# A fused cross-attention and mixture-of-experts kernel: shifts leave VectorE, copies come to it, and the order of three queues is rewritten

## The chip, the cores and the metric

One Trainium2 chip, 8 cores, each of which does one batch element of the same program. The metric is the device time of one launch in microseconds, by the slowest core.

## The reference

```python
x = x + cross_attention(layernorm(x), ctx, ctx, mask)   # 16 heads of 8, S = 256, D = 128
x = x + moe(layernorm(x))
# moe: scores = sigmoid(x @ router.T); best 2 of 4 groups (by the sum of their best two), then best 4 of 16
#      experts; their scores divided by their sum, times 2.5, are the combine weights
#      routed = sum over experts of weight * (silu(x @ gate.T) * (x @ up.T)) @ down.T    (I = 64)
#      shared = the same with one expert of 128 hidden features, unweighted
```

x and ctx are 8 x 256 x 128 in fp32. The second LayerNorm's scale 1/std is applied after the projections, since it commutes with them.

## The kernel before

Each engine's program is written out by hand as a list of steps, and semaphores are the only link between the engines; the order of a list is the order in which that engine works. A core holds its 256 tokens as TT = 2 tiles of 128.

Attention. A *unit* u (0 to 15) is a pair of heads of a tile, four units are a *quad* (0 to 3), quads 0 and 1 belong to tile 0. TensorE's scores(q) writes the four banks ps_s of a quad, and waits until the maxima of the quad before are done. VectorE's maxima(u) (L889) adds the mask, writes the sum to sco in SBUF and takes the maximum of each row, two instructions a unit. shift(u) subtracts the maximum from sco; SHIFT_ON says on which engine: P is GpSimd with both heads in one instruction (L304), D VectorE (L897), A ScalarE with one instruction a head (L708), S one head on ScalarE and one on GpSimd. turn(u) on TensorE (L446) transposes the shifted scores, four 128x128 in fp32, into one of two banks ps_t; it waits for the exponentials of u - 2. exps(u) on ScalarE (L718) writes prob. weigh(q, n) (L461) multiplies half a quad by the values and by a column of ones, 16 matmuls into ps_o; its first half waits for keep_o(q - 1), which copies ps_o to o_raw (ScalarE L724, the last one VectorE L903). turn_o(q) transposes o_raw into ps_chain, over_sums(q) on VectorE (L910, L912) divides by the sums. For a tile then follow turn_back, keep_o_t (ScalarE), project_o (L486) and residual (VectorE, L921).

Between. variance2 and centre2 (L939) are the second LayerNorm's, rsqrt2 (GpSimd, L310) its 1/std. turn_x(t) transposes the centred tile; keep_x2 (ScalarE) makes its rounded part x2_high, low_x2 (VectorE, L948) the remainder. route(t) (L495, L496) multiplies both by the router, in fp32, into ps_chain; tanh(t) (L742) follows after idle_silu (L677) has loaded ScalarE's second table. routing(t, step) is the selection of experts on VectorE, 13 small steps of at most 20 columns, L966 (sig), L967 (sc), L971 (pair_max) to L1006, between which other work is placed.

Experts. The gate and up weights are split in a rounded part, high_weights(p) (ScalarE, L737), and the remainder, low_weights(p) (GpSimd, L322), in five parts: p = 0 the shared expert with 256 columns, p = 1 to 4 with 512 columns. gate_up(i), i = 5 t + p, is three matmuls (high x high, low x high, high x low; L522, L523, L526) into the banks ps_s[0], ps_s[1], ps_s[2], ps_t[0] in turn; for tile 0 it waits for both parts of its weights. silu(i), hidden(i), a multiplication by the combine weights (weigh_hidden, GpSimd L330 or VectorE L1043), turn_hidden, keep_hidden and project_down (L561) follow, and result stores a tile.

GpSimd's list before, as far as it is touched (TensorE's and ScalarE's are in the diff with their context):

```python
shift(0); shift(1); shift(2); low_weights(0); shift(4); shift(6); low_weights(1)
shift(8); shift(10); low_weights(2); shift(12); shift(14); low_weights(3)
rsqrt2(0); low_weights(4); rsqrt2(1); weigh_hidden(2)
```

The queue of SyncE loads x, then the middle block (mask, w_v, w_o, biases, router), gate and up weights in two halves, and the down weights; ScalarE's queue loads the front block.

Of the kernel before, what the change touches and what calls it, by code (L numbers as in the profile page):

```python
# [46 lines left out]
HEADS_ON = {"P": {"P": (0, 1)}, "A": {"A": (0, 1)}, "D": {"D": (0, 1)}, "S": {"A": (0,), "P": (1,)}, "T": {"D": (0,), "P": (1,)},  # L47
            "U": {"A": (0,), "D": (1,)}}
SHIFT_ON = "SPPDPAPDPAPDPAPD"
# [53 lines left out]
def gate_up_of(p):  # L103

    return slice(chunks_of(p).start * 2 * P, chunks_of(p).stop * 2 * P)
# [4 lines left out]
GATE_UP_HALVES = slice(0, gate_up_of(SECOND_LOAD).start), slice(gate_up_of(SECOND_LOAD).start, 2 * HIDDEN)  # L110
# [12 lines left out]
MIDDLE, MIDDLE_N = columns(mask=TT * S, w_v=D, b_v=D, b_o=D, w_o=D, router=E, b_e=E)  # L123


def build(nc, x, front, middle, w_gate_up, w_down, out):
# [5 lines left out]
    with es:  # L132
# [13 lines left out]
        gate_up_t, down_t = sb("gate_up_t", [P, 2 * HIDDEN]), sb("down_t", [P, NC, D])  # L146
# [4 lines left out]
        wo_t, router_t, b_e = mid_sb[:, MIDDLE["w_o"]], mid_sb[:, MIDDLE["router"]], mid_sb[:, MIDDLE["b_e"]]  # L151
# [40 lines left out]
        gate_up_high, gate_up_low = sb("gate_up_high", [P, 2 * HIDDEN], f32r), sb("gate_up_low", [P, 2 * HIDDEN], f32r)  # L192
# [46 lines left out]
        logits_done, r_tanh_ready = sem("logits_done"), sem("r_tanh_ready")  # L239
# [41 lines left out]
        def _(pool):  # L281
# [18 lines left out]
            def shift(u):  # L300
                heads = shifted_heads("P", u)
                at = slice(heads[0], heads[-1] + 1)
                pool.wait_ge(maxed, maxed_before(u, heads[-1]))
                nc.gpsimd.tensor_tensor(sco[:, u, at], sco[:, u, at], mx[:, u, at].unsqueeze(2).to_broadcast([P, len(heads), S]),  # L304
                                        ALU.subtract).then_inc(shifted["P"], 1)
# [30 lines left out]
            shift(2)  # L336
            low_weights(0)
            shift(4)
            shift(6)
            low_weights(1)  # L340
            shift(8)
            shift(10)
            low_weights(2)
            shift(12)
            shift(14)
            low_weights(3)
            rsqrt2(0)
# [8 lines left out]
        def _(pe):  # L356
# [135 lines left out]
            def route(t):  # L492

                pe.wait_ge(x2_low_ready, t + 1)
                nc.tensor.matmul(ps_chain[t][:, 0:E], x2_high[:, t, :].bitcast(f32), router_t, start=True, stop=False)  # L495
                nc.tensor.matmul(ps_chain[t][:, 0:E], x2_low[:, t, :].bitcast(f32), router_t, start=False, stop=True)\  # L496
                    .then_inc(logits_done, 1)

            def gate_up(i):
                t, p = divmod(i, PARTS)  # L500
                n = 2 * len(chunks_of(p)) * P
                if t == 0:
                    pe.wait_ge(weights_high, p + 1)
                    pe.wait_ge(weights_low, p + 1)
                if i < 3:

                    pe.wait_ge(maxed, maxed_quads(QUADS))
                elif i == 3:

                    pe.wait_ge(exps_done, UNITS - 1)  # L510
                else:

                    pe.wait_ge(hid_ready, i - 2 if i == STAGES - 1 else i - 3)
                if p == 0:
                    pe.wait_ge(x2_high_ready, t + 1)
                cols = gate_up_of(p)
# [32 lines left out]
            def project_down(i):  # L549
                t, p = divmod(i, PARTS)  # L550
                if i == 0:
                    pe.wait_ge(down_loaded, 16)
                if p == 0:

                    pe.wait_ge(r_tanh_ready, t + 1)
# [41 lines left out]
            turn_o(0)  # L597
            turn(6)
            turn(7)
            weigh(1, 0)  # L600
            weigh(1, 1)
# [3 lines left out]
            turn_o(1)  # L605
            turn(10)
            turn(11)
            turn_back(0)
            weigh(2, 0)
            project_o(0)  # L610
            weigh(2, 1)
            turn(12)
            turn(13)
            turn(14)
            turn_o(2)
            turn(15)
# [3 lines left out]
            route(0)  # L620
            turn_o(3)
            gate_up(0)
# [11 lines left out]
            route(1)  # L634
# [23 lines left out]
        def _(act):  # L658
# [53 lines left out]
            def exps(u):  # L712
                act.wait_ge(turned, u + 1)
                mine = len(shifted_heads("A", u))

                for at, sign in ((slice(0, mine), -1.0), (slice(mine, 2), 1.0)):
                    if at.start < at.stop:
                        last = nc.scalar.activation(prob[:, u, at].rearrange("p n k s -> p (n k s)"),  # L718
                                                    ps_t[u % 2][:, at.start * S:at.stop * S], ACT.Exp, scale=sign)
                last.then_inc(exps_done, 1)  # L720

            def keep_o(q):
                act.wait_ge(weighted, q + 1)
                nc.scalar.copy(o_raw[:, q].rearrange("p n s -> p (n s)"), ps_o[:, 0:2 * P]).then_inc(o_kept, 1)  # L724
# [103 lines left out]
        def _(dve):  # L828
# [246 lines left out]
            shift(3)  # L1075
# [6 lines left out]
            shift(7)  # L1082
            over_sums(0)
# [118 lines left out]
```

## Time and profile before

| what | us |
|---|---|
| median of 2 runs | 49.53 (both 49.53) |
| the profiled execution | 49.92 |
| its span on the slowest core | 47.8 |
| busy: TensorE, VectorE, ScalarE, GpSimd | 40.5, 34.0, 30.8, 24.0 |

The span goes from the first to the last instruction of core 0; the rest of the 49.92 lies around it. The other cores' spans are 46.3 to 47.7, and TensorE's granted clock is 0.996 or more on every core. L12 is line 12 of the kernel before. PE is TensorE, DVE VectorE, ACT ScalarE, POOL GpSimd; matmul ends are modelled, so that neighbours overlap by some 0.1 us, and so do instructions of ScalarE.

### The profile page before, as it was taken

What the parts mean: (1) busy time and instruction counts of PE and PEld (TensorE: products, weight loads), DVE (VectorE), ACT (ScalarE), POOL (GpSimd) and SP (SyncE); (2) the same over time, 40 slices, a digit from 0 to 9 for tenths busy, and PEclk for the clock granted to TensorE, in tenths of its full rate; (3) what the DMA queues carried; (4) which work ended last, traced back from release to release, by engine and by line L of the source; (5) the groups of instructions that cost most, each with busy time, mean ns of one, the idle gap of its engine ahead of it and who ended that gap; (6) DMA issues with size and microseconds to landing.
All of it is one profiled execution on the core that took longest, in us unless ns stands there. A gap on an engine that the chain in (4) does not pass through costs nothing.

```text
span 47.8 us, 1157 instructions; the slowest of 8 cores (46.3 to 47.8 us)
## 1 busy us (share of the span) xinstructions
PE 40.5 (85%) x383; PEld 31.0 (65%) x383; DVE 34.0 (71%) x169; ACT 30.8 (64%) x75; POOL 24.0 (50%) x36
## 2 busy tenths in 40 slices
PE   2999499495899899979989799999969999979900
PEld 1334168374978578657947577878849789959700
DVE  1008635329999999999999995389996998985020
ACT  0897339008589999997996899933669286084100
POOL 3991500234984979879987989500247000470000
PEclk9999999999999999999999999999999999999999
DMA  0380179899930000000000000000000000001001
GB/s 0 63 249 19 14 195 328 194 291 364 399 151 0 21 0 0 0 0 0 0 14 0 0 0 0 0 7 0 0 0 0 14 0 0 0 0 52 3 0 55
DMA packets 1157, 2.90 MB, mean 61 GB/s; under 512 B 128, under 2 KB 512, under 8 KB 1152
## 3 DMA queue, kind: packets, MB, share of 16 engines
q1 hardware_dynamic: 1008, 2.57, 17.6%
q10 hardware_dynamic: 144, 0.26, 1.7%
q8 instruction: 3, 0.05, 0.4%
q14 instruction: 2, 0.02, 0.1%
HBM read 2.70 MB, written 0.13 MB: 59 GB/s over the span
## 4 chain that ended last, share of the span: by engine, by line
PE 37%; DMA 18%; ACT 16%; DVE 12%; POOL 6%; issue 5%; DVEq 0%; ACTq 0%
DMA mid_sb<-middle 11%; PE ps_t L446 8%; ACT prob L718 8%; DMA x_in<-x 6%; POOL sco L304 4%; PE ps_s L561 4%; PE ps_c L561 4%; PE ps_s L430 3%; DVE sco L889 2%; PE ps_o L546 2%; PE ps_s L526 2%; PE ps_t L546 2%; PE ps_s L522 2%; PE ps_s L523 2%; ACT gate_up_high L737 2%
## 5 line engine op out<-in xcount | busy, mean ns | idle before, releaser
L889 DVE CUSTOM_DVE_ANT_0 sco<-ps_s,mid_sb 128x256 f32<-128x256 f32 x32 | 11.4, 417 | 1.6 <-PE ps_s L430 1.6
L304 POOL TENSOR_TENSOR sco<-sco,mx 128x512 f32<-128x512 f32 (+1 forms) x9 | 8.9, 994 | 2.9 <-DVE mx L889 2.7
L446 PE MATMUL ps_t<-ident,sco 128*128 128x128 f32 x64 | 8.9, 277 | 1.2 <-ACT sco L708 0.7
L718 ACT ACTIVATE prob<-ps_t 128x512 f32<-128x512 f32 (+1 forms) x17 | 9.0, 571 | 1.2 <-PE ps_t L446 1.0
L446 PEld LDWEIGHTS ps_t<-ident,sco 128*128 128x128 f32 x64 | 7.0, 141 | 2.4 <-POOL sco L304 1.2
L322 POOL TENSOR_TENSOR gate_up_low<-gate_up_t,gate_up_high 128x512 fp32r<-128x512 f32 (+1 forms) x5 | 7.2, 1445 | 0.9 <-ACT gate_up_high L737 0.9
L461 PE MATMUL ps_o<-prob,v_ext 128*32 128x128 f32 x128 | 4.9, 278 | 0.3 <-ACT prob L718 0.3
L330 POOL TENSOR_TENSOR hid_w<-hid,e_w 128x256 f32<-128x256 f32 x4 | 2.6, 674 | 5.1 <-DVE hid L1019 5.1
L361 PE MATMUL ps_s<-zeros 128*128 128x512 bf16 (+1 forms) x12 | 4.3, 503 | 0.9 <-POOL zeros L282 0.9
L708 ACT ACTIVATE sco<-sco,mx 128x256 f32<-128x256 f32 x7 | 3.3, 508 | 2.6 <-DVE mx L889 2.6
L749 ACT ACTIVATE g_act<-ps_s,rstd 128x256 f32<-128x256 f32 (+1 forms) x8 | 3.5, 451 | 2.1 <-PE ps_s L526 2.1
L461 PEld LDWEIGHTS ps_o<-prob,v_ext 128*32 128x32 f32 x128 | 3.0, 109 | 1.6 <-ACT prob L718 0.9
L897 DVE TENSOR_TENSOR sco<-sco,mx 128x512 f32<-128x512 f32 x4 | 3.9, 973 | 0.1
L522 PE MATMUL ps_s<-gate_up_high,x_high 128*128 128x512 f32 (+1 forms) x9 | 3.6, 399 | 0.0
L361 PEld LDWEIGHTS ps_s<-zeros 128*128 128x128 bf16 x12 | 1.5, 128 | 3.0 <-issue 1.9
L526 PE MATMUL ps_s<-gate_up_high,x_low 128*128 128x512 f32 (+1 forms) x9 | 3.2, 356 | 0.0
L310 POOL TENSOR_TENSOR rstd<-var,neg_half 128x1 f32<-128x1 f32 x2 | 1.1, 554 | 4.1 <-DVE var L933 4.1
L523 PE MATMUL ps_s<-gate_up_low,x_high 128*128 128x512 f32 (+1 forms) x9 | 3.1, 342 | 0.0
L737 ACT CAST gate_up_high<-gate_up_t 128x512 fp32r<-128x512 f32 (+1 forms) x5 | 2.9, 575 | 0.0
L315 POOL TENSOR_TENSOR x_bias<-x_in,mid_sb 128x256 f32<-128x256 f32 x1 | 0.7, 725 | 3.8 <-DMA mid_sb<-middle 3.8
L889 DVE DVE_READ_ACCUMULATOR2_ANT mx<- 128x1 f32 x32 | 2.6, 81 | 0.0
L561 PEld LDWEIGHTS ps_c<-down_t,hid_t 128*128 128x128 f32 x18 | 2.4, 191 | 0.2
(163 smaller groups left out, 92.1 us busy)
## 6 DMA issues: line engine op xcount, KB each, us to landing
gate_up_t<-w_gate_up SPq DMA_DIRECT2D x1, 768.0 KB, 8.7
down_t<-w_down SPq DMA_DIRECT2D x1, 576.0 KB, 9.7
mid_sb<-middle SPq DMA_DIRECT2D x1, 528.0 KB, 5.5
gate_up_t<-w_gate_up SPq DMA_DIRECT2D x1, 384.0 KB, 7.4
front_sb<-front ACTq DMA_DIRECT2D x1, 257.0 KB, 3.3
x_in<-x SPq DMA_DIRECT2D x1, 128.0 KB, 2.9
out<-y_sb SPq DMA_DIRECT2D x2, 64.0 KB, 1.5
```

The source lines that it names most:

```text
L304: nc.gpsimd.tensor_tensor(sco[:, u, at], sco[:, u, at], mx[:, u, at].unsqueeze(2).to_broadcast([P, len(heads), S]), ALU.subtract).then_inc ...
L322: nc.gpsimd.tensor_tensor(gate_up_low[:, cols], gate_up_t[:, cols], gate_up_high[:, cols].bitcast(f32), ALU.subtract).then_inc(weights_low, 1)
L361: nc.tensor.matmul(bank[:, 0:cols], zeros[:].to_broadcast([P, P]), zeros[:].to_broadcast([P, cols]), start=True, stop=True)
L446: last = nc.tensor.transpose(ps_t[u % 2][:, at:at + P], sco[:, u, n, k * P:(k + 1) * P], ident[:])
L461: last = nc.tensor.matmul(ps_o[r * ROWS:(r + 1) * ROWS, n * P:(n + 1) * P], v_ext[:, k, g * PER_QUAD + r, :], prob[:, first + r // 2, r % ...
L522: nc.tensor.matmul(out, x2_high[:, t, :], gate_up_high[:, cols], start=True, stop=False)
L523: nc.tensor.matmul(out, x2_high[:, t, :], gate_up_low[:, cols], start=False, stop=False)
L526: last = nc.tensor.matmul(out, x2_low[:, t, :], gate_up_high[:, cols], start=False, stop=True)
L561: last = nc.tensor.matmul(ps_down[t][min(p, 1)], hid_t[:, t, c, :], down_t[:, c, :], start=(c < 2), stop=(c == 0 or c == NC - 1))
L718: last = nc.scalar.activation(prob[:, u, at].rearrange("p n k s -> p (n k s)"), ps_t[u % 2][:, at.start * S:at.stop * S], ACT.Exp, scale=sign)
L889: nc.vector.tensor_tensor_reduce(out=sco[:, u, m, :], in0=ps_s[r][:, n * S:(n + 1) * S], in1=mask_sb[:, t, :], scale=1.0, scalar=LOWEST, o ...
L897: nc.vector.tensor_tensor(sco[:, u, at], sco[:, u, at], mx[:, u, at].unsqueeze(2).to_broadcast([P, len(heads), S]), ALU.subtract).then_inc ...
```

## The change

1. Shifts: SHIFT_ON changes so that VectorE has only one head of unit 15. Of the odd units 3 to 13 one head goes to ScalarE and one to GpSimd. All engines now compute maximum minus score, so that an exponential of a unit is always one instruction with scale -1.
2. keep_o(0) to (2) move from ScalarE to VectorE, and so does the rounded part of x for tile 0 (high_x2).
3. turn_o(q) moves between the two halves of weigh(q + 1). On TensorE turn_back(0), project_o(0) and turn_o(2) come later among the turns.
4. On ScalarE high_weights(1) and (4) come earlier, and keep_o_t(0) comes behind shift(15) and exps(13).
5. On GpSimd low_weights(1) to (4) move behind the last shift.
6. The router's 16 columns become part of the shared gate_up (272 columns in place of 256): route(t) goes, and tanh reads the logits from gate_up's bank. gate_up(4) and gate_up(9), which write those banks again, wait for the tanh; project_down no longer does. The 16 columns move from the middle load to the first gate_up load.

```diff
-SHIFT_ON = "SPPDPAPDPAPDPAPD"
+SHIFT_ON = "SPPSPSPSPSPSPSPU"        # U: {"A": (0,), "D": (1,)}
...
+GATE_UP_N = 2 * HIDDEN + E
+        def logits_of(t):
+            return gate_up_banks[t * PARTS % 4][:, 2 * P:2 * P + E]
...
 # gpsimd
             shift(0)
             shift(1)
             shift(2)
+            shift(3)
             low_weights(0)
             shift(4)
+            shift(5)
             shift(6)
+            shift(7)
+            shift(8)
+            shift(9)
+            shift(10)
+            shift(11)
+            shift(12)
+            shift(13)
+            shift(14)
             low_weights(1)
-            shift(8)
-            shift(10)
+            rsqrt2(0)
             low_weights(2)
-            shift(12)
-            shift(14)
             low_weights(3)
-            rsqrt2(0)
             low_weights(4)
             rsqrt2(1)
...
 # tensor: in gate_up(i)
+                if i >= 4 and (i - 4) % PARTS == 0:
+                    pe.wait_ge(r_tanh_ready, (i - 4) // PARTS + 1)
...
             scores(2)
-            turn_o(0)
             turn(6)
             turn(7)
             weigh(1, 0)
+            turn_o(0)
             weigh(1, 1)
             turn(8)
             turn(9)
             scores(3)
-            turn_o(1)
             turn(10)
             turn(11)
-            turn_back(0)
             weigh(2, 0)
-            project_o(0)
+            turn_o(1)
             weigh(2, 1)
             turn(12)
+            turn_back(0)
             turn(13)
+            project_o(0)
             turn(14)
+            turn(15)
             turn_o(2)
-            turn(15)
             turn_x(0)
             weigh(3, 0)
             weigh(3, 1)
-            route(0)
+            gate_up(0)
             turn_o(3)
-            gate_up(0)
             gate_up(1)
...
             gate_up(5)
-            route(1)
...
 # scalar
             exps(1)
+            shift(3)
             high_weights(0)
             exps(2)
+            high_weights(1)
             exps(3)
             shift(5)
-            high_weights(1)
-            keep_o(0)
             exps(4)
             exps(5)
+            shift(7)
             high_weights(2)
             exps(6)
             exps(7)
             shift(9)
-            keep_o(1)
             exps(8)
             exps(9)
+            shift(11)
             high_weights(3)
             exps(10)
             exps(11)
+            high_weights(4)
+            shift(13)
+            exps(12)
+            shift(15)
+            exps(13)
             keep_o_t(0)
-            shift(13)
-            keep_o(2)
-            exps(12)
-            exps(13)
-            high_weights(4)
             exps(14)
             exps(15)
-            keep_x2(0)
             idle_silu()
...
 # vector
             maxima(3)
-            shift(3)
             values()
...
             maxima(7)
-            shift(7)
-            over_sums(0)
+            keep_o(0)
             maxima(8)
...
             maxima(11)
-            shift(11)
-            over_sums(1)
+            over_sums(0)
+            keep_o(1)
             maxima(12)
             maxima(13)
+            over_sums(1)
             maxima(14)
-            residual(0)
             maxima(15)
             shift(15)
+            residual(0)
             variance2(0, 0)
+            keep_o(2)
             variance2(0, 1)
             centre2(0)
             variance2(0, 2)
             over_sums(2)
+            high_x2(0)
             low_x2(0)
             half_rstd(0)
-            keep_last_o()
+            keep_o(3)
```

## Rows read from the trace of the kernel before

**Rows 1.** The page's chain that ended last, by engine.

```profile
PE 37%; DMA 18%; ACT 16%; DVE 12%; POOL 6%; issue 5%; DVEq 0%; ACTq 0%
```

**Rows 2.** That chain in order of time: start us, us, what.

```profile
18.00 0.45 PE ps_s L430 x8
...
34.76 0.44 DVE hid_w L1043
...
36.16 0.13 PE ps_s L495 x2
36.29 0.22 PE ps_s L496 x2
```

**Rows 3.** Groups by line and form: xcount | busy us, mean ns | idle before.

```profile
L889 DVE CUSTOM_DVE_ANT_0 sco<-ps_s,mid_sb 128x256 f32<-128x256 f32 x32 | 11.4, 417 | 1.6 <-PE ps_s L430 1.6
...
L304 POOL TENSOR_TENSOR sco<-sco,mx 128x512 f32<-128x512 f32 x8 | 8.3, 1042 | 1.4 <-DVE mx L889 1.3
L718 ACT ACTIVATE prob<-ps_t 128x512 f32<-128x512 f32 x15 | 8.3, 597 | 0.7 <-PE ps_t L446 0.5
...
L897 DVE TENSOR_TENSOR sco<-sco,mx 128x512 f32<-128x512 f32 x4 | 3.9, 973 | 0.1
L708 ACT ACTIVATE sco<-sco,mx 128x256 f32<-128x256 f32 x7 | 3.3, 508 | 2.6 <-DVE mx L889 2.6
...
L737 ACT CAST gate_up_high<-gate_up_t 128x512 fp32r<-128x512 f32 x4 | 2.5, 617 | 0.0
...
L304 POOL TENSOR_TENSOR sco<-sco,mx 128x256 f32<-128x256 f32 x1 | 0.6, 614 | 1.4 <-DVE mx L889 1.4
...
L903 DVE COPY o_raw<-ps_o 128x256 f32<-128x256 f32 x1 | 0.4, 426 | 0.3 <-PE ps_o L461 0.3
```

**Rows 4.** GpSimd's timeline, 16 to 48 us: start us, us, what [idle before].

```profile
17.19 1.04 POOL L304 TENSOR_TENSOR sco<-sco,mx 128x512 f32<-128x512 f32 x1 [0.34 <-DVE mx L889]
18.19 1.74 POOL L322 TENSOR_TENSOR gate_up_low<-gate_up_t,gate_up_high 128x512 fp32r<-128x512 f32 x1
...
26.74 1.74 POOL L322 TENSOR_TENSOR gate_up_low<-gate_up_t,gate_up_high 128x512 fp32r<-128x512 f32 x1
28.70 0.56 POOL L310 TENSOR_TENSOR rstd<-var,neg_half 128x1 f32<-128x1 f32 x1 [0.22 <-DVE var L933]
29.22 1.28 POOL L322 TENSOR_TENSOR gate_up_low<-gate_up_t,gate_up_high 128x512 fp32r<-128x512 f32 x1
34.38 0.55 POOL L310 TENSOR_TENSOR rstd<-var,neg_half 128x1 f32<-128x1 f32 x1 [3.88 <-DVE var L933]
```

**Rows 5.** VectorE's timeline, 16 to 48 us.

```profile
17.84 0.94 DVE L897 TENSOR_TENSOR sco<-sco,mx 128x512 f32<-128x512 f32 x1
...
26.58 0.74 DVE L897 TENSOR_TENSOR sco<-sco,mx 128x512 f32<-128x512 f32 x1
...
27.79 0.77 DVE L939 TENSOR_SCALAR xc<-x,mv 128x128 f32<-128x128 f32 x1
...
29.61 0.14 DVE L943 TENSOR_SCALAR rstd_half<-rstd 128x1 f32<-128x1 f32 x1
...
31.08 0.17 DVE L966 TENSOR_SCALAR sig<-r_tanh 128x16 f32<-128x16 f32 x1 [0.63 <-ACT r_tanh L742]
31.16 0.17 DVE L967 SCALAR_TENSOR_TENSOR sc<-r_tanh,be_half 128x16 f32<-128x16 f32 x1
...
31.62 0.16 DVE L971 TENSOR_TENSOR pair_max<-sc 128x8 f32<-128x8 f32 x1
...
33.96 0.28 DVE L939 TENSOR_SCALAR xc<-x,mv 128x128 f32<-128x128 f32 x1
```

**Rows 6.** TensorE's timeline, 16 to 48 us.

```profile
16.21 0.64 PE L461 MATMUL ps_o<-prob,v_ext 128*32 128x128 f32 x16 [0.16 <-ACT prob L718]
16.91 1.09 PE L446 MATMUL ps_t<-ident,sco 128*128 128x128 f32 x8
...
27.98 0.60 PE L446 MATMUL ps_t<-ident,sco 128*128 128x128 f32 x4
```

More of the change, by code:

```diff
@@ L45 @@
 QUADS = UNITS // PER_QUAD
-HEADS_ON = {"P": {"P": (0, 1)}, "A": {"A": (0, 1)}, "D": {"D": (0, 1)}, "S": {"A": (0,), "P": (1,)}, "T": {"D": (0,), "P": (1,)},
-            "U": {"A": (0,), "D": (1,)}}
-SHIFT_ON = "SPPDPAPDPAPDPAPD"
+HEADS_ON = {"P": {"P": (0, 1)}, "S": {"A": (0,), "P": (1,)}, "U": {"A": (0,), "D": (1,)}}
+SHIFT_ON = "SPPSPSPSPSPSPSPU"
 ROUTED_PART = 2 * P
@@ L103, in gate_up_of @@
 def gate_up_of(p):
-    return slice(chunks_of(p).start * 2 * P, chunks_of(p).stop * 2 * P)
+    return slice(chunks_of(p).start * 2 * P + (E if p else 0), chunks_of(p).stop * 2 * P + E)
+GATE_UP_N = 2 * HIDDEN + E
 SECOND_LOAD = 2
-GATE_UP_HALVES = slice(0, gate_up_of(SECOND_LOAD).start), slice(gate_up_of(SECOND_LOAD).start, 2 * HIDDEN)
+GATE_UP_HALVES = slice(0, gate_up_of(SECOND_LOAD).start), slice(gate_up_of(SECOND_LOAD).start, GATE_UP_N)
 def columns(**widths):
@@ L122 @@
 FRONT, FRONT_N = columns(b_q=1, b_k=1, ctx=S, w_k=D, w_q=D)
-MIDDLE, MIDDLE_N = columns(mask=TT * S, w_v=D, b_v=D, b_o=D, w_o=D, router=E, b_e=E)
+MIDDLE, MIDDLE_N = columns(mask=TT * S, w_v=D, b_v=D, b_o=D, w_o=D, b_e=E)
 def build(nc, x, front, middle, w_gate_up, w_down, out):
@@ L145, in build @@
         mid_sb = sb("mid_sb", [P, MIDDLE_N])
-        gate_up_t, down_t = sb("gate_up_t", [P, 2 * HIDDEN]), sb("down_t", [P, NC, D])
+        gate_up_t, down_t = sb("gate_up_t", [P, GATE_UP_N]), sb("down_t", [P, NC, D])
         b_q, b_k = front_sb[:, FRONT["b_q"]], front_sb[:, FRONT["b_k"]]
@@ L150, in build @@
         mask_sb = mid_sb[:, MIDDLE["mask"]].rearrange("p (t s) -> p t s", t=TT)
-        wo_t, router_t, b_e = mid_sb[:, MIDDLE["w_o"]], mid_sb[:, MIDDLE["router"]], mid_sb[:, MIDDLE["b_e"]]
+        wo_t, b_e = mid_sb[:, MIDDLE["w_o"]], mid_sb[:, MIDDLE["b_e"]]
         zeros = sb("zeros", [P, 1], bf16)
@@ L190, in build @@
         e_sum, e_guard, e_inv, e_rec = (sb(f"e_{what}", [P, TT]) for what in ("sum", "guard", "inv", "rec"))
-        gate_up_high, gate_up_low = sb("gate_up_high", [P, 2 * HIDDEN], f32r), sb("gate_up_low", [P, 2 * HIDDEN], f32r)
+        gate_up_high, gate_up_low = sb("gate_up_high", [P, GATE_UP_N], f32r), sb("gate_up_low", [P, GATE_UP_N], f32r)
         g_act = sb("g_act", [P, TT, HIDDEN])
@@ L238, in build @@
         x2_turned, x2_high_ready, x2_low_ready = sem("x2_turned"), sem("x2_high_ready"), sem("x2_low_ready")
-        logits_done, r_tanh_ready = sem("logits_done"), sem("r_tanh_ready")
+        r_tanh_ready = sem("r_tanh_ready")
         route_step = sems("route_step", TT)
@@ L303, in shift @@
                 pool.wait_ge(maxed, maxed_before(u, heads[-1]))
-                nc.gpsimd.tensor_tensor(sco[:, u, at], sco[:, u, at], mx[:, u, at].unsqueeze(2).to_broadcast([P, len(heads), S]),
+                nc.gpsimd.tensor_tensor(sco[:, u, at], mx[:, u, at].unsqueeze(2).to_broadcast([P, len(heads), S]), sco[:, u, at],
                                         ALU.subtract).then_inc(shifted["P"], 1)
@@ L490, in turn_x @@
                 nc.tensor.transpose(ps_chain[t][:, 0:P], xc2[:, t, :], ident[:]).then_inc(x2_turned, 1)
[L492 to L497, printed above, removed]
             def gate_up(i):
                 t, p = divmod(i, PARTS)
-                n = 2 * len(chunks_of(p)) * P
+                cols = gate_up_of(p)
+                n = cols.stop - cols.start
                 if t == 0:
@@ L513, in gate_up @@
                     pe.wait_ge(hid_ready, i - 2 if i == STAGES - 1 else i - 3)
+                if i >= 4 and (i - 4) % PARTS == 0:
+                    pe.wait_ge(r_tanh_ready, (i - 4) // PARTS + 1)
                 if p == 0:
                     pe.wait_ge(x2_high_ready, t + 1)
-                cols = gate_up_of(p)
                 if i == STAGES - 1:
@@ L552, in project_down @@
                     pe.wait_ge(down_loaded, 16)
-                if p == 0:
-                    pe.wait_ge(r_tanh_ready, t + 1)
                 pe.wait_ge(hid_t_ready[i], 1)
@@ L713, in exps @@
                 act.wait_ge(turned, u + 1)
[L714 to L719, printed above, removed]
+                last = nc.scalar.activation(prob[:, u].rearrange("p n k s -> p (n k s)"), ps_t[u % 2][:], ACT.Exp, scale=-1.0)
                 last.then_inc(exps_done, 1)
-            def keep_o(q):
-                act.wait_ge(weighted, q + 1)
-                nc.scalar.copy(o_raw[:, q].rearrange("p n s -> p (n s)"), ps_o[:, 0:2 * P]).then_inc(o_kept, 1)
             def keep_o_t(t):
@@ L739, in tanh @@
             def tanh(t):
-                act.wait_ge(logits_done, t + 1)
+                act.wait_ge(gate_up_done, t * PARTS + 1)
                 act.wait_ge(half_ready, t + 1)
-                nc.scalar.activation(r_tanh[:, t, :], ps_chain[t][:, 0:E], ACT.Tanh, scale=rstd2_half[:, t:t + 1]).then_inc(r_tanh_ready, 1)
+                nc.scalar.activation(r_tanh[:, t, :], logits_of(t), ACT.Tanh, scale=rstd2_half[:, t:t + 1]).then_inc(r_tanh_ready, 1)
             def silu(i):
@@ L896, in shift, with keep_o @@
                 dve.wait_ge(maxed, maxed_before(u, heads[-1]))
-                nc.vector.tensor_tensor(sco[:, u, at], sco[:, u, at], mx[:, u, at].unsqueeze(2).to_broadcast([P, len(heads), S]),
+                nc.vector.tensor_tensor(sco[:, u, at], mx[:, u, at].unsqueeze(2).to_broadcast([P, len(heads), S]), sco[:, u, at],
                                         ALU.subtract).then_inc(shifted["D"], 1)
-            def keep_last_o():
-                dve.wait_ge(weighted, QUADS)
-                nc.vector.tensor_copy(o_raw[:, QUADS - 1].rearrange("p n s -> p (n s)"), ps_o[:, 0:2 * P]).then_inc(o_kept, 1)
+            def keep_o(q):
+                dve.wait_ge(weighted, q + 1)
+                nc.vector.tensor_copy(o_raw[:, q].rearrange("p n s -> p (n s)"), ps_o[:, 0:2 * P]).then_inc(o_kept, 1)
             def over_sums(q):
@@ L943, in half_rstd, with high_x2 @@
                 nc.vector.tensor_scalar(rstd2_half[:, t:t + 1], rstd2[:, t:t + 1], 0.5, None, ALU.mult).then_inc(half_ready, 1)
+            def high_x2(t):
+                dve.wait_ge(x2_turned, t + 1)
+                nc.vector.tensor_copy(x2_high[:, t, :], ps_chain[t][:, 0:P]).then_inc(x2_high_ready, 1)
             def low_x2(t):
@@ L1178 @@
     up = _np.concatenate([a["ffn_sh_up_w"], a["ffn_up_w"].reshape(E * I, D)])
-    w_gate_up = _np.concatenate([w[features_of(p)] for p in range(PARTS) for w in (gate, up)]).T
+    rows = [w[features_of(p)] for p in range(PARTS) for w in (gate, up)]
+    w_gate_up = _np.concatenate([*rows[:2], a["ffn_router_weight"], *rows[2:]]).T
     w_down = _np.concatenate([a["ffn_sh_down_w"].T, a["ffn_down_w"].transpose(0, 2, 1).reshape(E * I, D)])
@@ L1188 @@
             "middle": [tokens(a["mask_Bx1xSxS2_ff0"][b, 0]), a["xattn_w_v"].T, on_all(a["xattn_b_v"]),
-                       on_all(a["xattn_b_o"]), a["xattn_w_o"].T, a["ffn_router_weight"].T, on_all(a["ffn_e_bias"])],
+                       on_all(a["xattn_b_o"]), a["xattn_w_o"].T, on_all(a["ffn_e_bias"])],
         }
```

## The prediction

> **What bounds the kernel now.** I read the chain that ended last first, by engine [rows 1], then in order of time [rows 2], then each engine's own timeline around the moved steps. TensorE has the largest share, but it isn't one engine: every unit of attention goes VectorE maxima, a subtraction ("shift"), four transposes, an exponential, a weighing. From 10 to 28 us these engines take turns. Then the chain goes over the tanh of the logits, which releases VectorE's sig at 31.08 [rows 5], through VectorE's routing of the first 128 tokens, which runs without a gap from pair_max at 31.62 [rows 5] to hid_w at 34.76 [rows 2], and into TensorE, which has no gap from the end of hid_w (35.2) until the last stage, with the two route matmul pairs (0.13 + 0.22 us) in its path at 36.16 and 36.29 [rows 2]. So three things price the change: when the attention ends, when pair_max can start, and what is cut from TensorE's tail.
>
> **Units of the sum** [rows 3]: maxima of a unit take two of 417 ns, overlapped to 0.69 us a unit; GpSimd's shift 1.04 us for two heads and 0.61 for one; ScalarE's shift of one head 0.51; an exponential 0.60; high_weights 0.62; on ScalarE the next starts 0.1 us before the last ends. VectorE's keep_o is 0.43. On TensorE a turn takes 0.52 (half of the 1.09 of eight transposes, less overlap [rows 6]), scores 0.45 [rows 2], a half weighing 0.57 (0.64 less overlap [rows 6]).
>
> **VectorE's relief.** It loses three two-head shifts and half of a fourth, 3.9 us in the rows for four [rows 3], so some 3.4, and takes on three keep_o (1.3) and high_x2(0) (about 0.29, as low_x2): 1.8 us less. Per quad of four units it then needs 2.8 + 0.4 + 0.4 = 3.6 us, TensorE 4 x 0.52 + 0.45 + 2 x 0.57 + 0.25 = 3.9. At present a quad lasts 4.3, so at most about 0.35 us a quad can come back, if nothing else is late.
>
> **What is late in its place, quad 1.** ScalarE gets shift(3) and high_weights(1) ahead of exps(3): 0.42 + 0.52 net, less 0.17 in which exps(2) waited for its transposes. exps(3) ends at 16.92 and weigh(0,1), which started at 16.21 [rows 6], starts at 16.95. On GpSimd low_weights(0) follows high_weights(0) (15.4) and the added half shift: 15.44 to 16.2, then shift(4) to 17.26, where turn(4) started at 16.91 [rows 6]. shift(5)'s head adds 0.57. turn(4) 17.5, turn(5) 18.04, scores(2) at 18.56 for 18.0 (the next stretch is anchored there). VectorE, although 0.45 us earlier with its maxima, now waits for these scores.
>
> **Quads 2 and 3.** The lag mostly stays: turn(7) waits for ScalarE's shift(7) (19.7), weigh(1,1) for exps(7) behind high_weights(2) (21.28), turn(11) for shift(11) (24.05). turn_o in the middle of the weighing costs nothing: it fills 0.25 of the wait for the exponential. scores(3) at 22.9, turn_o(1) at 25.14. VectorE's over_sums(1) now stands before maxima(14) and waits for that turn_o(1), until 25.6. So maxima(14) starts at 26.0, the first half of maxima(15) ends at 27.1.
>
> **The knot at the end of attention.** TensorE's order has project_o(0) ahead of turn(14), and it needs keep_o_t(0), which ScalarE now does after shift(15) and exps(13): 27.33 shift(15), 27.8 exps(13), keep_o_t(0) to 28.5. Queued behind project_o(0): turn(14) and turn(15), and behind these exps(14), (15) and the weighing. turn(15), at 27.98 before [rows 6], starts at 29.3, 1.3 us late. Were the quads to run at TensorE's pace (3.9 us), the same knot gives 28.4; these are the two ends, 0.45 and 1.3, and I take the upper, since its waits are each built on a row. The residual path moves too: residual(0) 29.1, statistics, keep_o(2) between, variance2(0,2) at 30.3, GpSimd's rsqrt2(0) 30.36 to 30.92 (before 28.70 to 29.26 [rows 4]). turn_x(0), both halves of weigh(3), gate_up(0) with the logits done at 32.05, tanh to 32.34. Without route(0) and keep_x2 the way from turn(15) to sig is not longer (3.05 against 3.1): sig could start at 32.37, for 31.08 [rows 5], 1.29 late.
>
> **The low weights beside the routing.** low_weights(1) follows shift(14), but (2), (3) and (4) stand behind rsqrt2(0): from 30.9 on three of them, back to back. Alone one takes 1.28 us, that at 29.22 [rows 4]. In the kernel before GpSimd had nothing to do while the routing ran (the row at 29.22 is its last until 34.38 [rows 4]). What happens when both engines read SBUF is in three places of the trace. VectorE's shift of two SBUF operands, issued at 17.84, lasted 0.94 us and ended 0.55 after GpSimd's shift (17.19 + 1.04 = 18.23) was over [rows 4, 5]; low_weights(1), issued at 18.19, lasted 1.74 and ended 1.15 after VectorE's end at 18.78. At 26.58 the same: 0.74 for the VectorE shift, and 1.74 for low_weights(3) issued in it [rows 4, 5]. And the centring of 128x128 at 27.79 took 0.77, for 0.28 at 33.96, where GpSimd was idle: it ended 0.08 after low_weights(3) did (28.48) [rows 4, 5]. Each waits for the whole instruction of the other, while the maxima, with one operand in PSUM, never do (417 ns in the mean of 32 [rows 3]). The Trainium skill (SBUF — State Buffer, "Who interferes with whom") says the same: a VectorE instruction with two SBUF inputs, or in a two-port mode, and a GpSimd one that reads SBUF exclude each other for the whole instruction. By that rule, the trace agrees, size doesn't matter; the rows show it at 128x128 and 128x512 alone.
>
> sc, pair_max, pair_sum, best_two, best_pair, g_pad, e_pad and e_w have two SBUF inputs, of 16 columns or fewer. If they behave alike: low_weights(2) 30.88 to 32.16, (3) to 33.40. sig comes at 32.37 and waits to 33.40. low_weights(4), issued at 33.36, runs when sig is through: 33.5 + 1.15 = 34.65. If sc, right behind sig, slips through with it, pair_max is the first to wait for 34.65, and starts at 34.7: 3.1 us after its 31.62. If low_weights(4) comes first, sc waits, and 0.46 us (sc to pair_max, [rows 5]) follow: 35.15, 3.5 late. No row decides it; I take the middle, 3.3. Bounds of this term over the 1.3 of lateness that is there anyway: 0 (small operands don't exclude) and 2.3.
>
> **TensorE's tail.** From pair_max on the order is the same and there was no gap up to 35.2 nor behind it, so the lateness is handed on whole. Out of the path goes route(1), 0.35; 16 columns in gate_up(5) give back 0.02. tanh(1) comes earlier, off the path. Nothing else: gate_up(4) and (9) wait for a tanh long done, the middle load is 8 KB of 528 shorter (about 0.05 at most, taken as nothing, as front and gate_up share the queues).
>
> **Sum:** +3.3 - 0.35 + 0.02 = +2.97. The profiled execution lasted 49.92 around its span of 47.8, so 52.9 for its like; the median of the runs is 49.53, 0.39 lower: 52.5. Own range: 51.7 (early end of the knot, 0.75 less) to 53.2.
>
> **Rivals.** (1) Small operands pass beside GpSimd: only the knot is left, +1.29 - 0.33: 50.5. For it: half_rstd (128x1) ran at 29.61 beside low_weights(4) in 0.14 us; against it, that one has one SBUF tensor and one column [rows 5], and rows 4 and 5 have no case of two small operands. (2) Not slower: VectorE's relief wins. It is one place: scores(2) and scores(3). If GpSimd has shift(4) done at 16.9 and ScalarE's exps(3) by 16.2, each quad starts 0.35 earlier, two quads 0.7; the knot then costs 0.45 - 0.7 and the tail gives 0.33 back: -0.6, 48.95, if the routing isn't blocked. The point is project_o(0): from 27.3 on it turns the gain into a loss. For it the 3.6 us of VectorE's quad; against it the queues of ScalarE and GpSimd above. (3) The exclusion hits GpSimd as well: each small VectorE instruction between pushes low_weights(4), and with it gate_up(4) and the second rsqrt2, by 0.2 to 0.4 and a second wait comes at centre2(1): 53.1 to 53.4, say 53.2.
>
> **Chances.** Forecast 0.60, (1) 0.20, (2) 0.11, (3) 0.09. A measurement of this kernel tells about 2% (1.0 us) from no change. Slower by over 2%: 0.60 + 0.09 + nearly half of (1), which sits on the border: 0.78. Within: 0.16. Faster: half of (2), 0.06. Range 50.1 to 53.3: it takes in (1) and leaves out (2) and a little on either side.
>
> **What would show it.** Right: GpSimd's L322 in a row from 31 to 35 us, a sig, sc or pair_max of over 0.5 us ending with one of them, no such wait in TensorE's gate_up; a gap of about 1 us ahead of project_o(0) on TensorE, released by o_t; scores of quads 2 and 3 some 0.5 late. Wrong: routing instructions of 0.16 us beside a running L322 (then 50.5), turn(15) before 28.2, or a tail from pair_max to the end other than 0.3 us shorter.

## The result, and the profile after

The changed kernel takes 53.38 us in the median of 11 runs, the kernel before 49.88 in the median of 10 beside them; ratio 1.0595, interval 1.054 to 1.0651: slower by some 3.0 us. Forecast were 3.0 us over the median shown then (52.5 over 49.53). Single cores lose TensorE clock in many executions of both kernels, which lengthens those; the ratio leaves them out, and core 1 of the profiled execution is such a one.

The page of the changed kernel, which is that of core 1, and its chain by engine, for [rows 1]:

```profile
span 52.4 us, 1145 instructions; the slowest of 8 cores (49.1 to 52.4 us)
...
PE 49%; ACT 19%; DMA 16%; DVE 8%; issue 3%; DVEq 0%
```

TensorE's share of the chain went from 37 to 49%, VectorE's from 12 to 8%; as core 1's TensorE ran at a lower clock for a part of it (its mean is 0.967), these shares say little of the change. The cores start their scores at different times (the loads differ), so I measure every kernel by one distance, from the start of scores(0) to that of the second y_sb, on cores whose clock was whole. Before it is 35.63 (9.83 to 45.46 on core 0). After, two values are seen: 38.58 (core 5, and within 0.05 cores 2, 3, 4, 6, 7) and 39.06 (core 0; core 1, its clock apart, has the same pattern behind sig).

That chain in order of time, on core 1 (scores(0) at 9.89), at the two places that the prediction names:

```profile
28.40 0.16 ACT o_t L722
...
28.60 0.50 PE ps_c L498 x2
...
32.80 0.90 DVE sig L965
33.70 1.22 DVE sc L966
```

The copy o_t, project_o(0) at once behind it, then sig and sc of 128x16, which take 0.90 and 1.22 us of the chain, for 0.17 each before [rows 5].

Three engines of core 5 (scores(0) at 9.19, that is 0.64 earlier than in [rows 4 to 6]). TensorE first: scores(2), scores(3), project_o(0), turn(14) and (15), gate_up(0).

```profile
17.88 0.51 PE L442 MATMUL ps_s<-k_pack,q_pack 32*128 32x256 f32 x8
...
22.21 0.51 PE L442 MATMUL ps_s<-k_pack,q_pack 32*128 32x256 f32 x8
...
27.89 0.49 PE L498 MATMUL ps_c<-mid_sb,o_t 128*128 128x128 f32 x2 [1.18 <-ACT o_t L722]
28.21 1.04 PE L458 MATMUL ps_t<-ident,sco 128*128 128x128 f32 x8
...
31.09 0.39 PE L530 MATMUL ps_s<-gate_up_high,x_high 128*128 128x272 f32 x1
```

Ahead of project_o(0) TensorE stands for 1.18 us and is released by o_t; turn(14) and (15) come behind it. scores(2) to scores(3) are 4.33 us, for 4.27 before: the quad isn't shorter. GpSimd and VectorE at the routing, which answer to [rows 4] and [rows 5]:

```profile
29.91 0.55 POOL L316 TENSOR_TENSOR rstd<-var,neg_half 128x1 f32<-128x1 f32 x1 [1.19 <-DVE var L927]
30.43 3.76 POOL L328 TENSOR_TENSOR gate_up_low<-gate_up_t,gate_up_high 128x512 fp32r<-128x512 f32 x3
36.72 0.55 POOL L316 TENSOR_TENSOR rstd<-var,neg_half 128x1 f32<-128x1 f32 x1 [2.53 <-DVE var L927]
```

```profile
29.48 0.29 DVE L933 TENSOR_SCALAR xc<-x,mv 128x128 f32<-128x128 f32 x1
...
32.08 0.90 DVE L965 TENSOR_SCALAR sig<-r_tanh 128x16 f32<-128x16 f32 x1 [0.42 <-ACT r_tanh L736]
32.89 0.16 DVE L966 SCALAR_TENSOR_TENSOR sc<-r_tanh,be_half 128x16 f32<-128x16 f32 x1
...
33.34 0.87 DVE L970 TENSOR_TENSOR pair_max<-sc 128x8 f32<-128x8 f32 x1
...
36.30 0.28 DVE L933 TENSOR_SCALAR xc<-x,mv 128x128 f32<-128x128 f32 x1
```

Three low_weights in a row last 3.76 us from 30.43. sig, issued at 32.08, ends at 32.98, just after the second of them (30.43 + 2 x 1.25 = 32.9); sc then goes through in 0.16, and pair_max, at 33.34, waits for the third and ends at 34.21. The centring (29.48, 36.30) takes 0.29 and 0.28, as GpSimd is idle at both times. On core 0 the race behind sig went the other way:

```profile
32.10 0.90 DVE L965 TENSOR_SCALAR sig<-r_tanh 128x16 f32<-128x16 f32 x1 [0.43 <-ACT r_tanh L736]
32.92 1.30 DVE L966 SCALAR_TENSOR_TENSOR sc<-r_tanh,be_half 128x16 f32<-128x16 f32 x1
...
34.52 0.15 DVE L970 TENSOR_TENSOR pair_max<-sc 128x8 f32<-128x8 f32 x1
```

There GpSimd's third low_weights came ahead of sc, which waited 1.30, and pair_max, held by nothing, ends 0.46 later than on core 5 (34.52 + 0.15 = 34.67 for 33.34 + 0.87 = 34.21; the two cores' scores(0) are 0.01 apart). These are the two cases of the prediction, one on six cores, one on two.

### The profile page after: what moved, and what is told of

It is laid out like the page before. It is cut to its first block, busy times and chain, and to the rows that moved or that the text cites. A ratio compares the mean times of both kernels' runs of the same rounds, so it can differ in the third digit from the quotient of the medians.

```text
span 52.4 us, 1145 instructions; the slowest of 8 cores (49.1 to 52.4 us)
## 1 busy us (share of the span) xinstructions
PE 42.7 (82%) x375; PEld 31.6 (60%) x375; DVE 34.5 (66%) x170; ACT 29.6 (56%) x71; POOL 26.1 (50%) x42
## 4 chain that ended last, share of the span: by engine, by line
PE 49%; ACT 19%; DMA 16%; DVE 8%; issue 3%; DVEq 0%
DMA mid_sb<-middle 11%; ACT prob L717 9%; PE ps_o L473 8%; PE ps_t L458 7%; DMA x_in<-x 5%; ACT sco L711 4%; PE ps_s L530 4%; PE ps_c L566 4%; PE ps_s L566 3%; PE ps_s L531 3%; PE ps_s L534 3%; DVE sc L966 2%; PE ps_t L554 2%; DVE sig L965 2%; ACT gate_up_high L731 2%
## 5 line engine op out<-in xcount | busy, mean ns | idle before, releaser
L310 POOL TENSOR_TENSOR sco<-mx,sco 128x512 f32<-128x512 f32 (+1 forms) x15 | 12.3, 843 | 4.3 <-DVE mx L883 4.2
L717 ACT ACTIVATE prob<-ps_t 128x512 f32<-128x512 f32 x16 | 9.1, 601 | 3.9 <-PE ps_t L458 3.9
L458 PE MATMUL ps_t<-ident,sco 128*128 128x128 f32 x64 | 9.6, 281 | 1.0 <-ACT sco L711 0.7
L328 POOL TENSOR_TENSOR gate_up_low<-gate_up_t,gate_up_high 128x512 fp32r<-128x512 f32 (+1 forms) x5 | 6.0, 1209 | 0.8 <-ACT gate_up_high L731 0.8
L711 ACT ACTIVATE sco<-sco,mx 128x256 f32<-128x256 f32 x8 | 4.1, 516 | 2.7 <-DVE mx L883 2.7
L373 PE MATMUL ps_s<-zeros 128*128 128x512 bf16 (+1 forms) x12 | 4.8, 554 | 0.9 <-POOL zeros L288 0.9
L530 PE MATMUL ps_s<-gate_up_high,x_high 128*128 128x512 f32 (+2 forms) x9 | 4.0, 441 | 0.2 <-ACT x_high L726 0.2
L531 PE MATMUL ps_s<-gate_up_low,x_high 128*128 128x512 f32 (+2 forms) x9 | 3.4, 382 | 0.0
L534 PE MATMUL ps_s<-gate_up_high,x_low 128*128 128x512 f32 (+2 forms) x9 | 3.4, 373 | 0.0
L749 ACT COPY hid_t<-ps_t 128x256 f32<-128x256 f32 (+1 forms) x5 | 1.8, 351 | 1.8 <-PE ps_t L554 1.8
```

The lines of the kernel that those rows point to most:

```text
L310: nc.gpsimd.tensor_tensor(sco[:, u, at], mx[:, u, at].unsqueeze(2).to_broadcast([P, len(heads), S]), sco[:, u, at], ALU.subtract).then_inc ...
L328: nc.gpsimd.tensor_tensor(gate_up_low[:, cols], gate_up_t[:, cols], gate_up_high[:, cols].bitcast(f32), ALU.subtract).then_inc(weights_low, 1)
L373: nc.tensor.matmul(bank[:, 0:cols], zeros[:].to_broadcast([P, P]), zeros[:].to_broadcast([P, cols]), start=True, stop=True)
L458: last = nc.tensor.transpose(ps_t[u % 2][:, at:at + P], sco[:, u, n, k * P:(k + 1) * P], ident[:])
L711: last = nc.scalar.activation(sco[:, u, n, :], sco[:, u, n, :], ACT.Identity, bias=mx[:, u, n:n + 1], scale=-1.0)
L717: last = nc.scalar.activation(prob[:, u].rearrange("p n k s -> p (n k s)"), ps_t[u % 2][:], ACT.Exp, scale=-1.0)
```

## The experiments

The edits are to the changed kernel unless said otherwise. "Path" is the distance defined above.

**Take the low weights' length away.** Parts 2 to 4 compute 16 of 512 low columns, and TensorE reads the high part in their place, so their product with the low half is left out.

```diff
                 cols = gate_up_of(p)
+                if p >= 2:
+                    cols = slice(cols.start, cols.start + 16)
...
+                    low = gate_up_low if p < 2 else gate_up_high
```

> The changed kernel, with the low weights of parts 2 to 4 computed for their first 16 columns only and the high part read in place of the rest (so these products leave out the low half). The pieces behind rsqrt2(0) are then some 0.1 to 0.3 us long. Theory 1 (VectorE's small two-operand instructions wait for whole GpSimd instructions): sig, sc and pair_max fall back to 0.17 us each from 0.90, 1.30 and 0.87, and the ratio to before goes from 1.06 to 1.02 or 1.025 (1.5 to 2.3 us less). Theory 2 (the small instructions are slow for another reason, or the time is lost in the knot at the end of attention alone): the ratio stays at 1.05 or more.

Ratio 1.0335 (1.0284 to 1.0385), path 37.19 on core 1 and 37.2 on the others: 1.39 less than the one case, 1.87 less than the other. VectorE on core 1:

```profile
32.30 0.17 DVE L968 TENSOR_SCALAR sig<-r_tanh 128x16 f32<-128x16 f32 x1 [0.42 <-ACT r_tanh L739]
32.38 0.17 DVE L969 SCALAR_TENSOR_TENSOR sc<-r_tanh,be_half 128x16 f32<-128x16 f32 x1
...
32.84 0.16 DVE L973 TENSOR_TENSOR pair_max<-sc 128x8 f32<-128x8 f32 x1
```

0.17, 0.17, 0.16: the waits are gone with the GpSimd instructions. The ratio is above the 1.02 to 1.025 that I had expected: these waits were worth less than I had them down for.

**The same from the other side.** The kernel before with nothing but GpSimd's list changed.

```diff
-shift(6); low_weights(1); shift(8); shift(10); low_weights(2); shift(12); shift(14); low_weights(3); rsqrt2(0); low_weights(4)
+shift(6); shift(8); shift(10); shift(12); shift(14); low_weights(1); rsqrt2(0); low_weights(2); low_weights(3); low_weights(4)
```

> The kernel before with one thing of the change: GpSimd's low_weights(1) to (4) behind the last shift, (2) to (4) behind rsqrt2(0). Theory 1: low_weights(2) to (4) run from 29.2 to 33.0, sig at 31.1 waits to 31.8, and pair_max or sc waits to 33.0: 1.3 to 1.8 us longer than before, ratio 1.027 to 1.037. Theory 2: ratio 1.00, since TensorE's gate_up(4) wants the last of them only at 33.7.

51.45 us (4 runs) for 49.96, without an interval; path 36.78 on cores 4 and 6, 1.15 longer than before, a little under the 1.3 expected. sig isn't late at all (scores(0) to sig 21.25, as before), and the waits alone make the difference. Core 6:

```profile
31.08 0.69 DVE L966 TENSOR_SCALAR sig<-r_tanh 128x16 f32<-128x16 f32 x1 [0.64 <-ACT r_tanh L742]
31.69 0.16 DVE L967 SCALAR_TENSOR_TENSOR sc<-r_tanh,be_half 128x16 f32<-128x16 f32 x1
...
32.14 0.88 DVE L971 TENSOR_TENSOR pair_max<-sc 128x8 f32<-128x8 f32 x1
```

**Room for the low weights.** All work is done, GpSimd's list alone is rearranged.

```diff
 shift(11)
+low_weights(1)
 shift(12); shift(13)
+low_weights(2)
 shift(14)
-low_weights(1); rsqrt2(0); low_weights(2); low_weights(3); low_weights(4)
+low_weights(3); rsqrt2(0); low_weights(4)
```

> The changed kernel, all its work done, with only GpSimd's list rearranged: low_weights(1) ahead of shift(12), (2) ahead of shift(14), (3) behind it, (4) behind rsqrt2(0), so that the last one ends at about the time of sig. Theory 1 (waiting for whole GpSimd instructions beside the routing): sig, sc, pair_max at 0.17 us or one short wait of them, the way from scores(0) to the second y_sb falls from 38.6 to about 37.2 us, ratio 1.03. Theory 2 (that time was lost elsewhere): 1.055 or more, and late shifts(12) and (14) could make it longer.

Ratio 1.0366 (1.0275 to 1.0457), path 37.18 on core 3: 1.40 less, as with the work left out. So the waits beside the routing cost 1.4 us on six cores and 1.9 on two.

**The knot.** ScalarE's keep_o_t(0) comes ahead of shift(15) and exps(13).

```diff
 exps(12)
+keep_o_t(0)
 shift(15)
 exps(13)
-keep_o_t(0)
 exps(14)
```

> The changed kernel with ScalarE's keep_o_t(0) ahead of shift(15) and exps(13). If the knot is what delays the end of attention, project_o(0) starts 0.9 us earlier, var2(0), rsqrt2(0) and the low weights with it, and since the routing's wait ends with the last low weights (which follow rsqrt2(0)), the whole kernel gains 0.6 to 0.9 us: ratio 1.043 to 1.048. If the weighing and the transposes set the end instead, under 0.3 us: 1.055.

Ratio 1.0456 (1.0376 to 1.0536), path 37.66 on core 5: 0.92 less. rsqrt2(0) and the low weights come 0.9 earlier too, and sig still waits 0.90. All eight cores are in the shorter of the two cases.

**Why the quads didn't shorten.** ScalarE's shift(7) and shift(11) stand ahead of the exponentials that preceded them, nothing else.

```diff
+shift(7)
 exps(4); exps(5)
-shift(7)
...
+shift(11)
 exps(8); exps(9)
-shift(11)
```

> The changed kernel with nothing moved but ScalarE's shift(7) and shift(11), each ahead of the two exponentials that stood before it, where ScalarE waited 0.9 us. If that order is what keeps the quads at 4.3 us, the way from scores(2) to scores(3) on TensorE falls to 4.0 and turn(7), turn(11) start right behind turn(6), turn(10). If GpSimd's four shifts a quad are the bound, the distance stays at 4.2 or more.

Core 2, TensorE from scores(2) to scores(3), and ScalarE:

```profile
18.17 0.51 PE L442 MATMUL ps_s<-k_pack,q_pack 32*128 32x256 f32 x8
18.60 1.13 PE L458 MATMUL ps_t<-ident,sco 128*128 128x128 f32 x8
...
22.21 0.51 PE L442 MATMUL ps_s<-k_pack,q_pack 32*128 32x256 f32 x8
```

```profile
16.39 0.92 ACT L711 ACTIVATE sco<-sco,mx 128x256 f32<-128x256 f32 x2
17.84 1.09 ACT L717 ACTIVATE prob<-ps_t 128x512 f32<-128x512 f32 x2 [0.53 <-PE ps_t L458]
```

4.04 us from 18.17 to 22.21, and the eight transposes behind scores(2) take 1.13 us in place of 1.42 on core 1 of the changed kernel. ScalarE does both shifts (0.92) in time in which it used to wait for transposes. Path 37.93 on core 4 and four others, 0.65 less; 38.48 on core 2, which with cores 1 and 3 is in the longer case, 0.58 less than core 0's 39.06. There was one run, of 52.43 us, so no ratio. GpSimd's queue wasn't the bound.

**The router in the gate_up**, alone, in the kernel before: the diff's hunks on columns, logits_of, gate_up, tanh and the loads, and gate_up(0) where route(0) stood.

> The kernel before with the router's 16 columns folded into the shared gate_up and nothing else (gate_up(0) stands in the place of route(0)). My term for the tail: 0.33 us shorter, ratio 0.993, out of route(1) on TensorE. Rival: route(1) was covered by another wait, and nothing is gained (1.000).

Ratio 0.9993 (0.9934 to 1.0052), path 35.54 on core 4: 0.09 less, not 0.33. TensorE of the kernel before, core 4, and of this one, core 4 (both with scores(0) at 9.32), and GpSimd of both:

```profile
35.62 0.37 PE L496 MATMUL ps_s<-mid_sb,x_low 128*128 128x16 f32 x2
35.84 0.42 PE L546 MATMUL ps_t<-ident,hid_w 128*128 128x128 f32 x2
```

```profile
35.25 0.39 PE L529 MATMUL ps_s<-gate_up_high,x_low 128*128 128x272 f32 x1
35.74 0.44 PE L549 MATMUL ps_t<-ident,hid_w 128*128 128x128 f32 x2
```

```profile
35.08 1.19 POOL L330 TENSOR_TENSOR hid_w<-hid,e_w 128x256 f32<-128x256 f32 x2 [0.67 <-DVE hid L1019]
```

```profile
35.07 1.18 POOL L337 TENSOR_TENSOR hid_w<-hid,e_w 128x256 f32<-128x256 f32 x2 [0.66 <-DVE hid L1017]
```

route(1) is gone, yet the transposes behind it start at 35.74 for 35.84, since they wait for GpSimd's hid_w, the first of the two that begin at 35.07 and take 0.59 each (35.66). The rival of the expectation holds: route(1) had filled that wait. Before, the same hid_w was ready at 35.08 + 0.59 = 35.67, only 0.17 us ahead of the transposes at 35.84.

**Reading or any work?** GpSimd's subtractions of parts 2 to 4 are replaced by memsets (the low halves of these parts are left out as zeros).

```diff
+                if p >= 2:
+                    nc.gpsimd.memset(scratch[:, p - 2], 0.0)
+                    nc.gpsimd.memset(gate_up_low[:, cols].bitcast(f32), 0.0).then_inc(weights_low, 1)
+                    return
```

> The changed kernel, with GpSimd's subtractions of parts 2 to 4 replaced by memsets of about the same total length (the low halves of these parts are left out as zeros). They write SBUF and read nothing. If VectorE's two-operand instructions wait for GpSimd's reads only, sc and pair_max take 0.17 us beside them; if any GpSimd instruction holds them, they wait 0.3 to 0.9 us as in the changed kernel. sig has one input, and what it does tells whether its wait is of the other kind.

Core 0, VectorE and GpSimd:

```profile
32.19 0.68 DVE L970 TENSOR_SCALAR sig<-r_tanh 128x16 f32<-128x16 f32 x1 [0.42 <-ACT r_tanh L741]
32.27 0.59 DVE L971 SCALAR_TENSOR_TENSOR sc<-r_tanh,be_half 128x16 f32<-128x16 f32 x1
...
33.07 0.16 DVE L975 TENSOR_TENSOR pair_max<-sc 128x8 f32<-128x8 f32 x1
```

```profile
31.88 0.95 POOL L330 MEMSET scratch<- 128x1024 f32 x1
32.78 0.55 POOL L331 MEMSET gate_up_low<- 128x512 f32 x1
```

pair_max takes 0.16 us at 33.07, inside GpSimd's memset of 32.78 to 33.33: with a GpSimd that only writes, two SBUF inputs don't wait. sig, one input and 16 columns, does wait: to 32.87, the end of the first memset (31.88 + 0.95 = 32.83). sc's 0.59 there is no wait of its own, since it ends where sig ends. There was one run, of 55.01 us, so no ratio. The Trainium skill (SBUF — State Buffer, "Who interferes with whom") says that a VectorE instruction with two SBUF inputs contends with a GpSimd instruction that reads SBUF, not with one that only writes it; this trace agrees (pair_max, 0.16 us). It also says that a VectorE instruction in a two-port mode contends with GpSimd, and counts tensor_scalar among those that can enter one; sig's wait would fit that, but no row shows the mode that it ran in.

**All repairs together.** GpSimd: low_weights(0) behind shift(7), (1) behind shift(11), (2) and (3) behind shift(14), (4) behind rsqrt2(0). ScalarE as below; VectorE's over_sums(1) behind maxima(15).

```diff
-exps(2); high_weights(1); exps(3); shift(5); exps(4); exps(5); shift(7); high_weights(2)
+exps(2); exps(3); shift(5); high_weights(1); shift(7); exps(4); exps(5); high_weights(2)
-shift(9); exps(8); exps(9); shift(11)
+shift(9); shift(11); exps(8); exps(9)
-high_weights(4); shift(13); exps(12); shift(15); exps(13); keep_o_t(0)
+shift(13); high_weights(4); shift(15); exps(12); keep_o_t(0); exps(13)
```

> The changed kernel with every stall that I found answered: low_weights(0) and (1) between quads, (2) and (3) behind shift(14), (4) behind rsqrt2(0); on ScalarE shift(7), (11) and (15) ahead of the exponentials of the unit before, keep_o_t(0) behind exps(12); on VectorE over_sums(1) behind maxima(15). If ScalarE's shift between two exponentials is what holds the quad at 4.3 us, turn(7) and turn(11) no longer wait 0.3 us, a quad takes 4.0, and the way from scores(0) to the second y_sb is 35.3 to 36.0 us, for 35.6 before: ratio 0.99 to 1.01. If quads are held by something else: 36.3 or more, ratio 1.02.

Ratio 1.0067 (1.0022 to 1.0112), path 36.01 on core 1. The three repairs measured singly sum to 1.40 + 0.92 + 0.65 = 2.97, which would give 35.61 if nothing overlapped, 0.40 less than measured. One loss stands on core 1:

```profile
27.65 1.03 DVE L933 TENSOR_SCALAR xc<-x,mv 128x128 f32<-128x128 f32 x1
```

```profile
25.90 2.69 POOL L328 TENSOR_TENSOR gate_up_low<-gate_up_t,gate_up_high 128x512 fp32r<-128x512 f32 x2
28.82 0.55 POOL L316 TENSOR_TENSOR rstd<-var,neg_half 128x1 f32<-128x1 f32 x1 [0.23 <-DVE var L927]
```

The centring of 128x128 waits for the second of two low_weights that begin at 25.90 (to 28.59) and lasts 1.03 for 0.28; before, at 27.79, it took 0.77 for the same reason [rows 5], and in the changed kernel 0.29. I had moved the wait from the routing to the centring. That this is the whole of the 0.40 isn't shown.

**Two of them on VectorE**, behind keep_o(0) and keep_o(1), on top of all these repairs.

```diff
 keep_o(0)
+low_weights(1)      # VectorE, with a semaphore of its own
...
 keep_o(1)
+low_weights(2)
```

> As e6_all, with low_weights(1) and (2) on VectorE behind keep_o(0) and keep_o(1), where it waits for scores, so that GpSimd has only (3) ahead of rsqrt2(0) and (4) behind it. If GpSimd's queue delays rsqrt2(0) and the centring in e6_all, 0.3 to 0.6 us less than that; if VectorE's two-operand instruction in the quad waits for the shift beside it and delays the next maxima or shift, 0.3 us more.

Path 35.74 on core 5, the centring 0.29. The path is 0.27 shorter than with all repairs together; VectorE's list changed as well, so the centring's share of that isn't shown. 51.89 us in the median of 4 runs (49.72 to 54.14), without a ratio; inconclusive in time. **And, on top of that, keep_o(2) ahead of residual(0):**

```diff
+keep_o(2)
 residual(0)
 variance2(0, 0)
-keep_o(2)
 variance2(0, 1)
```

> e7_low_on_dve with keep_o(2) ahead of residual(0), in a stretch in which VectorE waited 1.0 us. turn_o(2) no longer waits 0.16 us and the centring comes 0.3 us earlier: the way from scores(0) to the second y_sb is 35.4 us, for 35.6 before and 35.7 in e7_low_on_dve; ratio 0.990 to 1.000. If VectorE's relief and the folded router had been worth what I had them down for, it would be 0.98 or less.

Ratio 0.9906 (0.9868 to 0.9944): 0.9% faster than the kernel before, clear of 1 but small. Its path is 35.56 on core 0, only 0.07 shorter than before, and not the 35.4 expected; where the rest of the 0.5 us comes from, I didn't settle (it may lie ahead of scores(0) or in which core ends last).

## Why the prediction was right, and where it was not

The total was right, 2.97 us for 2.97 of the ratio. That it was right to the second digit is luck: the forecast took 0.2 us too much for the lateness of pair_max, since it stood in the middle of two cases and most cores took the shorter, and about 0.25 too much for the gain in the tail, and these cancel. Measured on core 5 against core 0 of before, from scores(0):

| term | forecast | measured |
|---|---|---|
| sig could start late (quads and knot) | +1.29 | +1.64 (22.89 for 21.25) |
| waits of sig, sc, pair_max | +2.0 | +1.39 by the run without them (1.87 on two cores) |
| tail, what is left | -0.33 | -0.08 |
| sum | +2.97 | +2.95 (38.58 for 35.63) |

- **Quads.** Both queues were late as worked out: weigh(0,1) at 16.99 on core 1 (forecast 16.95), scores(2) at 18.59 (18.56), scores(3) at 22.91 (22.9), project_o(0) at 28.60 (keep_o_t(0) to 28.5); core 1's scores(0) is 0.06 later than that of the core forecast from. VectorE's relief gave nothing, since it was ScalarE's order that set the quad; the run with shift(7) and (11) early shows it.
- **Knot.** Right in place and cause, worth 0.92 when undone. The way from turn(15) to sig was mis-sized: turn(15) came about when forecast, and sig came 0.35 us later than forecast. On core 5 weigh(3) starts 0.83 us after the modelled end of turn(15) (30.08 for 29.25), before 0.29 (28.87 for 28.58); between them now stands turn_o(2), at 29.41, which waited 0.16 us for keep_o(2). The prediction's list of that stretch leaves turn_o(2) out.
- **Waits.** The mechanism was right down to the lengths, and small operands do wait. From scores(0) the end of pair_max is 3.07 us late on core 5 (forecast for this case 3.1) and 3.52 on core 0 (forecast 3.5). Within that sig took more and the waits less than forecast, because the row of three low weights ends when it ends: it began only 0.19 later than forecast (30.43 + 0.64 = 31.07, for 30.88), sig 0.35, and most of a delay in front of the row's end is absorbed. The middle of 3.3 stood for cores that mostly took the shorter case.
- **Tail.** Here a step failed: "so the lateness is handed on whole. Out of the path goes route(1), 0.35". Of the 0.33 us that the tail was to give, 0.08 came. A chain without gaps didn't mean that each piece was on it: behind route(1) GpSimd's hid_w had been ready for only 0.17 us. In the run without the waits, too, what follows pair_max is only 0.1 shorter than before.
- Rival (1), small operands passing, fell with the runs without and with the low weights; rival (2) had its mechanism (a quad of 4.0) hidden behind an order of two steps on ScalarE; rival (3) didn't come: the three low weights took 3.76 us in a row, for 3 x 1.28, and centre2(1) 0.28.

## What to carry to other kernels

Before work is moved to an idle GpSimd queue, list what VectorE does at that time and count its SBUF inputs: instructions of 8 and 16 columns waited here until GpSimd's instruction of 512 was over (0.87 to 1.30 us for 0.17), and sig, with one SBUF input, waited too. A relief of the busiest engine shortens a pipeline only if no other engine's order of steps holds it; look at what stands ahead of the step waited for, and whether that engine was idle a moment earlier. When a cut lies on a chain without gaps, look for the second-latest releaser of the step behind it: its distance is all that the cut can give.

## What the runs showed of the hardware that I had not expected

With GpSimd's memsets in a row, sig took 2.5 us on cores 2, 5 and 7 and 1.14 on core 1, through more than one of them (0.66 to 0.68 on the other four). Core 5:

```profile
32.04 2.50 DVE L970 TENSOR_SCALAR sig<-r_tanh 128x16 f32<-128x16 f32 x1 [0.42 <-ACT r_tanh L741]
32.12 2.42 DVE L971 SCALAR_TENSOR_TENSOR sc<-r_tanh,be_half 128x16 f32<-128x16 f32 x1
...
34.75 0.16 DVE L975 TENSOR_TENSOR pair_max<-sc 128x8 f32<-128x8 f32 x1
```

```profile
31.73 0.95 POOL L330 MEMSET scratch<- 128x1024 f32 x1
32.62 0.52 POOL L331 MEMSET gate_up_low<- 128x512 f32 x1
33.09 0.95 POOL L330 MEMSET scratch<- 128x1024 f32 x1
33.98 0.52 POOL L331 MEMSET gate_up_low<- 128x512 f32 x1
```

Issued at 32.04, it was through at 34.54, behind the last memset (34.50), though three memsets had begun after it. With subtractions in the row sig got its turn behind the one that was running on every core of the changed kernel (0.90 us). Why memsets differ stays open.

And TensorE's clock after a wait. On core 1 of the changed kernel TensorE stood 1.78 us for over_sums(3):

```profile
33.50:35.30 1.80, 0.07 (x1) 0.00 (x0) 1.77 (x6) 0.00 (x0) 1.38 (x2) 1.00 0.02 5
35.30:39.60 4.30, 4.25 (x14) 3.56 (x15) 3.57 (x24) 1.27 (x4) 0.55 (x1) 0.60 0.00 0
39.60:46.40 6.80, 6.57 (x48) 5.81 (x47) 5.80 (x34) 3.81 (x12) 1.75 (x3) 1.00 0.01 2
```

The first column is the stretch, the number 1.00 or 0.60 behind the five engines the granted clock: whole while TensorE stood, 0.60 in the 4.3 us behind that (in the mean mostly the lower level, 1.2 GHz), and whole again; a matmul of 512 columns took 0.63 us there, for 0.39. Core 0 had the same gap of 1.78 us and no such fall behind it, so the gap alone doesn't explain it; that part stays open.
